# A graph attention kernel on one core: exponentials packed and divided on VectorE, the identity added by TensorE, and the last rows turned without the DMA queue

## Chip, cores and metric

The kernel runs on one core of a Trainium2 chip (trn2). The metric is the device time of one execution in microseconds (us), the median of the timed runs.

## The reference, cut to what matters

There are 128 graphs of 64 nodes with 256 features. Three layers of graph attention and feed-forward work are followed by a linear map with a sum of label biases. L is 3, D is 256, the hidden width is 1024.

```python
h = relu(layernorm(x))
for l in range(3):                                  # layer l
    s = (h @ a_i)[:, :, None] + (h @ a_j)[:, None, :] + b
    s = where(s >= 0, s, 0.2 * s)
    attn = softmax(where(adj + I > 0, s, -inf), axis=-1)
    u = layernorm(h + attn @ h) * g1 + beta1        # (attn + I) @ h
    ff = gelu(u @ W1 + b1) @ W2 + b2
    h = layernorm(u + ff) * g2 + beta2
x = x + h
r = relu(layernorm(x))
out = x + r + r @ (Wl[0] + Wl[1]).T + take(bias, adj).sum(2)
```

## The kernel before, in words

**Tiling.** 512 rows (four tiles of 128 rows, each two graphs) make a group; there are G = 16 groups. A group passes three layers, so there are 48 units. ORDER (line 62) lists for each slot j which layer is next: 48 slots, three layers of different groups interleaved, and at the end four units of layer 1 and four of layer 2 (groups 12 to 15 in slots 44 to 47). All work is written out by hand, per engine, as `body(j)` for j from -3 to 50. One body covers several units in different stages: e = j+3 (input), s = j+2 (scores and exponentials), w = j+1 (mixing, first normalization, turning h), now = j (feed-forward), v = j-1 (end of feed-forward, second normalization), a2 = j-2 and a3 = j-3 (for units that end a group: last normalization and last map). Within a body, c = 0..7 counts the eight chunks of the hidden width. Each engine executes its list in order and waits on semaphores; SyncE (SP) issues all DMAs, in order too.

**Feed-forward.** For each chunk, TensorE's `first_product` (L1055) makes six f16 products of 512 columns (weight high half by activation high and low half, weight low half by activation high half, for two halves of the features). ScalarE applies gelu (L690) and writes the high half in f16 (L694), VectorE the low half `act_lo` (L834). Three chunks later `second_product` (L1063) makes twelve f16 products of 256 columns. The chunk results are held in three PSUM tiles, so `first_product` of chunk c waits for the low half of chunk c-3.

**Softmax.** VectorE makes the scores and subtracts the row maximum (L903 to L912). ScalarE writes the exponentials as two diagonal blocks of 64x64 for each tile into `expd`, a zeroed f32 tile of 128x128 (L734, two instructions on 64 partitions each). VectorE sums the rows (L943), adds row_sum times the identity to each of the four tiles (L946), and squares the sum for the epsilon of the following normalization (L948, L1006), as the probabilities are not divided: the normalization that follows removes the factor. TensorE turns the four tiles (`transpose`, L1095) at c = 0 of the next body, ScalarE copies the result to `pt` (L713), TensorE multiplies it with x (L1111).

**Turning h.** The high half `h_hi` (ScalarE, L723) and the low half `h_lo` (VectorE, L921) are turned by DMA transposes that SP issues (L403) into `ht`; TensorE waits for both ahead of chunk 0 (L1086).

**End of a group.** GpSimd scales the normalized rows and adds the original x, loaded again from memory by SP, to which the last beta was added (L594, L624, L628). VectorE takes statistics (L877), ScalarE normalizes (L753) and writes the high half (L757), VectorE the low half (L936), SP turns both through the DMA queue, TensorE maps them (L1156) and adds the counts of labels (L1158). The counts come from comparisons of the turned adjacency with thresholds (ScalarE's Sign, L703; for the last group VectorE, L927), summed by TensorE with `pick` (L1124), and copied by ScalarE (L708). VectorE makes the result (L964), SP stores it (L507).

## Time and profile before

| | |
|---|---|
| three timed runs | 1303.52 us median (1302.24 to 1303.73) |
| the profiled execution | 1305.3 us |
| its span, first to last instruction | 1303.5 us |
| instructions | 24820 |
| mean granted TensorE clock, as a share of full speed | 0.992 |
| VectorE, ScalarE, GpSimd busy | 88%, 82%, 66% of the span |

The profile gives for every instruction its start, its duration, its line in the kernel, and, where an engine stood idle before it, what ended that idle time. PE is TensorE's matmuls, PEld its weight loads, DVE is VectorE, ACT ScalarE, POOL GpSimd, SPq the instructions with which SyncE issues DMAs. A matmul record includes its latency, so records overlap; the distance from start to start is what one costs.

### The profile page before, as it was taken

The page shows a single profiled execution, that of the slowest core. Times are in us where ns is not written, and L with a number is a line of the kernel's source. Part 1 is how long each engine was busy: PE and PEld are TensorE (multiplying, and loading weights), DVE is VectorE, ACT ScalarE, POOL GpSimd, SP SyncE. Part 2 cuts the span into 40 slices and gives each one's busy share as a digit, 9 for nine tenths or more (in the row PEclk, how much of TensorE's full clock was granted, in tenths as well). Part 3 has the DMA queues.
Part 4 walks back from the last instruction along what each step waited for, and adds up shares of the span by engine and source line. Part 5 has one row for each costly group of instructions (what it writes and reads, how often), then busy time and mean ns, then how long its engine had stood idle before and what let it go on. Part 6 is the DMA issues. An engine that isn't in the chain of part 4 may idle for free.

```text
span 1303.5 us, 24820 instructions
## 1 busy us (share of the span) xinstructions
PE 1243.6 (95%) x8256; PEld 860.6 (66%) x8256; DVE 1146.8 (88%) x3386; ACT 1066.0 (82%) x1735; POOL 857.9 (66%) x1151
## 2 busy tenths in 40 slices
PE   5899999999999999999999999999999999999995
PEld 4566666666766667676666767667676666766664
DVE  6789989998998989989899898989999889888855
ACT  3687888878888978888888888788978887787884
POOL 2446767766776767675776766676766666666773
PEclk9899999999999999999999999999999999999998
DMA  8221221303223131230423114133221311120133
GB/s 286 38 53 33 37 49 34 80 17 74 62 41 99 37 73 38 36 92 17 82 46 73 37 26 101 18 74 70 62 54 17 73 34 34 38 52 18 41 90 105
DMA packets 177678, 76.26 MB, mean 59 GB/s; under 512 B 146128, under 2 KB 173840, under 8 KB 177552
## 3 DMA queue, kind: packets, MB, share of 16 engines
q1 hardware_dynamic: 177552, 74.69, 24.9%
q8 instruction: 65, 1.06, 0.3%
q14 instruction: 61, 0.50, 0.1%
HBM read 32.72 MB, written 8.39 MB: 32 GB/s over the span
## 4 chain that ended last, share of the span: by engine, by line
PE 48%; ACT 18%; DVE 16%; POOL 8%; issue 7%; DMA 1%; SPq 1%; ACTq 0%; POOLq 0%; DVEq 0%
PE ps_h L1059 19%; PE ps_f L1072 18%; PE ps_a L1111 5%; ACT ps_h L690 4%; DVE dots_junk L866 4%; ACT y L739 3%; DVE act_lo L834 3%; POOL rstd L540 2%; POOL hb L584 2%; POOL hb L588 2%; ACT L690 2%; PE ps_a L1156 2%; DVE stats L884 2%; ACT L734 2%; ACT act_hi L694 1%
## 5 line engine op out<-in xcount | busy, mean ns | idle before, releaser
L1059 PE MATMUL ps_h<-ht,w_hi 128*128 128x512 f16 x1536 | 459.7, 381 | 23.5 <-DVE act_lo L834 20.3
L1072 PE MATMUL ps_f<-w_hi,act_hi 128*128 128x256 f16 x1536 | 419.3, 273 | 0.0
L1072 PE MATMUL ps_f<-w_hi,act_lo 128*128 128x256 f16 x1536 | 419.3, 273 | 0.0
L1072 PE MATMUL ps_f<-w_lo,act_hi 128*128 128x256 f16 x1536 | 419.3, 273 | 0.0
L690 ACT ACTIVATE ps_h<-ps_h,b_f 128x512 f32<-128x512 f32 x384 | 252.0, 656 | 159.3 <-PE ps_h L1059 158.1
L834 DVE SCALAR_TENSOR_TENSOR act_lo<-ps_h,act_hi 128x512 f16<-128x512 f32 x384 | 258.5, 684 | 59.1 <-ACT act_hi L694 58.1
L1059 PE MATMUL ps_h<-ht,w_lo 128*128 128x512 f16 x768 | 292.6, 381 | 0.0
L540 POOL TENSOR_TENSOR rstd<-var,half 128x4 f32<-128x4 f32 x128 | 158.6, 1239 | 164.2 <-DVE neg_mean L1007 92.8
L1059 PEld LDWEIGHTS ps_h<-ht,w_hi 128*128 128x128 f16 x1536 | 147.9, 98 | 139.5 <-issue 20.3
L694 ACT ACTIVATE act_hi<-ps_h 128x512 f16<-128x512 f32 x384 | 229.7, 598 | 12.2
L1072 PEld LDWEIGHTS ps_f<-w_lo,act_hi 128*128 128x128 f16 x1536 | 150.5, 98 | 53.4 <-issue 0.3
L1072 PEld LDWEIGHTS ps_f<-w_hi,act_hi 128*128 128x128 f16 x1536 | 150.5, 98 | 48.7 <-issue 0.3
L1072 PEld LDWEIGHTS ps_f<-w_hi,act_lo 128*128 128x128 f16 x1536 | 150.5, 98 | 17.6
L588 POOL TENSOR_TENSOR hb<-hb,c_r 128x256 f32<-128x256 f32 x192 | 146.3, 792 | 3.8
L946 DVE SCALAR_TENSOR_TENSOR expd<-ident,row_sum,expd 128x128 f32<-128x128 f32 x192 | 138.8, 781 | 1.7
L584 POOL TENSOR_TENSOR hb<-h,g_r 128x256 f32<-128x256 f32 x192 | 137.8, 750 | 0.0
L624 POOL TENSOR_TENSOR xs<-y,g_r 128x256 f32<-128x256 f32 x128 | 95.4, 745 | 62.8 <-ACT y L739 62.8
L1059 PEld LDWEIGHTS ps_h<-ht,w_lo 128*128 128x128 f16 x768 | 75.4, 98 | 91.7 <-issue 1.7
L557 POOL TENSOR_TENSOR diag<-delta,s_ij 128x256 f32<-128x256 f32 x48 | 29.5, 614 | 143.3 <-DVE s_ij L866 143.3
L739 ACT ACTIVATE y<-y,shift,rstd 128x256 f32<-128x256 f32 x192 | 104.6, 594 | 12.6 <-POOL shift L542 11.7
L628 POOL TENSOR_TENSOR xs<-xs,beta_r 128x256 f32<-128x256 f32 x128 | 103.0, 805 | 10.0
L866 DVE CUSTOM_DVE_ANT_0 dots_junk<-xs,attn_r,attn_b_r 128x256 f32<-128x256 f32 x192 | 102.0, 531 | 2.6 <-DMA attn_b_r<-in_attn_b 2.5
(105 smaller groups left out, 1987.9 us busy)
## 6 DMA issues: line engine op xcount, KB each, us to landing
x_in<-in_x SPq DMA_DIRECT2D x16, 512.0 KB, 4.7
stage<-in_x SPq DMA_DIRECT2D x16, 512.0 KB, 4.2
out<-stage SPq DMA_DIRECT2D x32, 256.0 KB, 2.2
stage<-in_w SPq DMA_DIRECT2D x6, 1024.0 KB, 8.0
adjt_in<-in_adj_t SPq DMA_DIRECT2D x32, 128.0 KB, 3.3
adj_in<-in_adj SPq DMA_DIRECT2D x16, 128.0 KB, 2.6
attn_r<-in_attn_w SPq DMA_DIRECT2D x1, 768.0 KB, 5.1
ht<-h_hi SPq DMA_TRANSPOSE x48, 3.1
```

Of the source, the lines that this page charges most:

```text
L540: nc.gpsimd.tensor_tensor(rstd[:, ln, :], var[:, ln, :], half[:, :], ALU.pow).then_inc(done, 1)
L584: nc.gpsimd.tensor_tensor(hb[now.j % 2][:, r, :], h[now.j % 2][:, r, :], g1_r[:, now.p, :], ALU.mult).then_inc(hg_ready, 1)
L588: nc.gpsimd.tensor_tensor(hb[now.j % 2][:, r, :], hb[now.j % 2][:, r, :], c1_r[:, now.p, :], ALU.add).then_inc(hb_ready, 1)
L628: nc.gpsimd.tensor_tensor(to[:, r, :], to[:, r, :], rest(r), ALU.add).then_inc(x_ready, 1)
L690: nc.scalar.activation(held[:, :], held[:, :], ACT.Gelu, bias=b1_f[:, now.p, c:c + 1], scale=1.0 / (SA * SW)).then_inc(act_ready, 1)
L694: nc.scalar.activation(act_hi[:, c % RING, :], held[:, :], ACT.Copy, scale=SA).then_inc(act_hi_ready, 1)
L739: nc.scalar.activation(xn[:, r, :], y[:, r, :], ACT.Identity, bias=shift[:, LN_Y, r:r + 1], scale=rstd[:, LN_Y, r:r + 1]).then_inc(xn_read ...
L834: nc.vector.scalar_tensor_tensor(out=act_lo[:, chunk % RING, :], in0=ps_h[(u.j * C + chunk) % HELD][:, :], scalar=SA, in1=act_hi[:, chunk ...
L866: nc.vector.tensor_tensor_reduce(dots_junk[:, i, :], xs[X_OF[s.j]][:, r, :], attn_r[:, s.p, i, :], 1.0 / SA, attn_b_r[:, s.p:s.p + 1] if i ...
L946: nc.vector.scalar_tensor_tensor(out=expd[:, r, :], in0=ident[:, :], scalar=row_sum[:, r:r + 1], in1=expd[:, r, :], op0=ALU.mult, op1=ALU. ...
L1059: mm = nc.tensor.matmul(ps_h[(v.j * C + c) % HELD][:, :], a[:, v.p, k, c * P:(c + 1) * P], ht[v.j % 2][:, b, :, k, :], start=(k == 0 and n ...
L1072: mm = nc.tensor.matmul(ps_f[r // 2][:, r % 2, :], a[:, c % RING, r * P:(r + 1) * P], b[:, v.p, c, :], start=(c == 0 and r % 2 == 0 and n ...
```

## The change

Softmax: ScalarE writes all exponentials of a unit in one instruction into a packed tile `exps` (128x4x64). VectorE sums it, takes the reciprocal, and multiplies into the diagonal blocks of `expd` with two instructions of 64 partitions each. TensorE turns `expd` with `is_transpose=True` and adds the identity to all four tiles with one f16 product of 512 columns.

First product: the two high-by-high and the two low-weight products come ahead of those with the low half of h; the waits for the two DMA transposes are separate.

Start: TensorE makes 24 products of 512 columns on constants ahead of its first work; one more constant (`ident_h`) is set by GpSimd.

End: for the last unit, VectorE makes the residual rows, their statistics and their sums itself (`on_dve`), TensorE turns the last group's normalized rows (instead of the high and low halves through the DMA queue), and VectorE and ScalarE split them out of PSUM. The comparisons for the last group are made in slot 47 in space freed by the weights, their tally stands at (48, 7). For groups 14 and 15 the original x is not loaded again, as it is still in `x_in`; GpSimd adds the last beta at the end of slot 46. For groups that end directly behind each other the second four comparisons on ScalarE move from chunk 1 to chunk 3. SP turns both high parts ahead of the low parts. The diff, cut:

```diff
-                 1: {(2, 0): range(0, 4), (2, 1): range(4, 8)}}
+                 1: {(2, 0): range(0, 4), (2, 3): range(4, 8)}}
...
+        def on_dve(unit):
+            return unit.j == U - 1
+        def end_rows(i):
+            return (ps_h[2][:, :], ps_t[:, :])[i]
+        def again(g):
+            return x_in[g % 2] if g >= G - 2 else x_again
+        def last_x(g):
+            return hb[0] if g == G - 1 else x2[g % 2]
...  SyncE
+            def load_turned_end():
+                sp.wait_ge(second, (SLOT_OF[G - 1, 0] + 1) * 2 * C)
+                for s in range(2):
+                    sp.dma_start(adjt_end[s * N:(s + 1) * N, :], adjt_g[G - 1]).then_inc(adjt_end_loaded, 16)
...
+                if j == U - 2:
+                    load_turned_end()
...
-                if a2.ends():
+                if a2.ends() and a2.group() < G - 1:
...
+                    for i, rows_of, ready in ((0, r_hi, r_hi_ready), (1, r_lo, r_lo_ready)):
...  GpSimd
-                if a2.ends() and now.there():
+                if a2.ends() and v.there():
...
+                if j == U - 2:
+                    for g in (G - 2, G - 1):
+                        pool.wait_ge(in_ready, (g + 1) * R)
+                        add_last_beta(g)
...  ScalarE
+                    if (j, c) == (U + 1, 1):
+                        act.wait_ge(counted, G)
+                        nc.scalar.activation(counts_end, ps_counts_end, ACT.Copy, scale=SL * 2).then_inc(counts_ready, 1)
...
-                        wait(act, p_turned, s.done(1))
-                        wait(act, added, s.done(R))
-                        for i in range(2):
-                            rows = slice(i * N, (i + 1) * N)
-                            nc.scalar.activation(expd[rows, :, rows], shifted[rows, :, :], ACT.Exp, bias=ln_sp[rows, :]).then_inc(exp_ready, 1)
+                        wait(act, normed, s.done(2))
+                        nc.scalar.activation(exps[:, :, :], shifted[:, :, :], ACT.Exp, bias=ln_sp[:, :]).then_inc(exp_ready, 1)
...
-                    if c == (2 if now.there() else 6) and a2.ends():
+                    if c == (2 if v.there() else 6) and a2.ends():
...
+                    if (j, c) == (U + 1, 7):
+                        act.wait_ge(end_turned, 2)
+                        nc.scalar.activation(turned_rows(G - 1)[:, 0, 2:4, :, :].rearrange("p r k i -> p (r k i)"), end_rows(1), ACT.Copy).then_inc(end_hi[1], 1)
...  VectorE
+                    if (j, c) == (U - 1, 4):
+                        dve.wait_ge(adjt_end_loaded, 32)
+                        dve.wait_ge(hidden, (SLOT_OF[G - 1, 1] + 1) * C)
+                        for l in range(LABELS // 2):
+                            nc.vector.tensor_scalar(over_end[:, l, :], adjt_end, labels[:, l:l + 1], 0.5, ALU.is_ge, ALU.subtract).then_inc(over_last, 1)
...
-                        nc.vector.tensor_reduce(row_sum[:, :], expd[:, :, :], AX_X, ALU.add).then_inc(sum_ready, 1)
+                        nc.vector.tensor_reduce(row_sum[:, :], exps[:, :, :], AX_X, ALU.add).then_inc(sum_ready, 1)
                         dve.wait_ge(sum_ready, s.done(1, 1))
-                        for r in range(R):
-                            nc.vector.scalar_tensor_tensor(out=expd[:, r, :], in0=ident[:, :], scalar=row_sum[:, r:r + 1], in1=expd[:, r, :],
-                                                           op0=ALU.mult, op1=ALU.add).then_inc(added, 1)
-                        nc.vector.scalar_tensor_tensor(out=u_eps[:, :], in0=row_sum[:, :], scalar=EPS * SA ** 2, in1=row_sum[:, :],
-                                                       op0=ALU.mult, op1=ALU.mult).then_inc(u_eps_ready, 1)
+                        nc.vector.reciprocal(inv_sum[:, :], row_sum[:, :]).then_inc(inv_ready, 1)
+                        dve.wait_ge(inv_ready, s.done(1, 1))
+                        wait(dve, p_turned, s.done(1))
+                        for i in range(2):
+                            rows = slice(i * N, (i + 1) * N)
+                            nc.vector.tensor_tensor(expd[rows, :, rows], exps[rows, :, :], inv_sum[rows, :].unsqueeze(2).to_broadcast([N, R, N]),
+                                                    ALU.mult).then_inc(normed, 1)
...
+                    if c == 4 and v.there() and on_dve(v):
+                        for r in range(R):
+                            nc.vector.scalar_tensor_tensor(out=last_x(g)[:, r, :], in0=y[:, r, :], scalar=mv[:, LN_Y, r, 0:1],
+                                                           in1=g2_r[:, L - 1, :], op0=ALU.subtract, op1=ALU.mult).then_inc(xg_last, 1)
+                        dve.wait_ge(y_rstd, v.done(2, 1))
+                        for r in range(R):
+                            nc.vector.scalar_tensor_tensor(out=last_x(g)[:, r, :], in0=last_x(g)[:, r, :], scalar=rstd[:, LN_Y, r:r + 1],
+                                                           in1=again(g)[:, r, :], op0=ALU.mult, op1=ALU.add).then_inc(x_last, 1)
...
+                        aggregate(LN_LAST, last_mv, G * R, last_var, scale=SL ** -2)
...  TensorE
+            def keep_busy(n):
+                for _ in range(n):
+                    nc.tensor.matmul(ps_h[1][:, :], pick[:, 0, :], pick[:, 0:ROWS // P, :].rearrange("p l r -> p (l r)"), start=True, stop=True)
...
-                for k in range(K):
-                    for n, (a, b) in enumerate(((w1_hi, 0), (w1_hi, 1), (w1_lo, 0))):
+                for n, (a, b) in enumerate(((w1_hi, 0), (w1_lo, 0), (w1_hi, 1))):
+                    if c == 0 and n != 1:
+                        pe.wait_ge(ht_in[b], v.done(16, 16))
+                    for k in range(K):
...
+            BUSY = {(-BEFORE, 0): 24}
...
-                        pe.wait_ge(added, w.done(R, R))
+                        pe.wait_ge(normed, w.done(2, 2))
                         for r in range(R):
-                            mm = nc.tensor.transpose(ps_t[:, r * P:(r + 1) * P], expd[:, r, :], ident[:, :])
+                            nc.tensor.matmul(ps_t[:, r * P:(r + 1) * P], expd[:, r, :], ident[:, :], start=(r == 0), stop=False, is_transpose=True,
+                                             skip_group_check=True)
+                        mm = nc.tensor.matmul(ps_t[:, :], ident_h[:, :], ident_h[:, :].unsqueeze(1).to_broadcast([P, R, P]), start=False, stop=True,
+                                              skip_group_check=True)
...
+                    if (j, c) == (U, 7):
+                        pe.wait_ge(over_last, LABELS // 2)
+                        for l in range(LABELS // 2):
+                            mm = nc.tensor.matmul(ps_counts_end, pick[:, l, :], over_end[:, l, :], start=(l == 0), stop=(l == LABELS // 2 - 1))
+                        mm.then_inc(counted, 1)
...
+                    if (j, c) in ((U + 1, 3), (U + 1, 5)):
+                        i = (c - 3) // 2
+                        pe.wait_ge(last_norm, (G - 1) * R + 2 * i + 2)
+                        for r in HALVES[i]:
+                            for k in range(K):
+                                mm = nc.tensor.transpose(end_rows(i)[:, ((r % 2) * K + k) * P:((r % 2) * K + k + 1) * P],
+                                                         last_n[:, r, k * P:(k + 1) * P], ident[:, :])
+                        mm.then_inc(end_turned, 1)
```

## Rows read from the trace of the kernel before

**Rows 1.** Page, part 1: busy us (share of the span) x instructions.
```profile
PE 1243.6 (95%) x8256; PEld 860.6 (66%) x8256; DVE 1146.8 (88%) x3386; ACT 1066.0 (82%) x1735; POOL 857.9 (66%) x1151
```
**Rows 2.** Stretch: length, busy us (instructions) of each engine, clock, DMA share, GB/s.
```profile
61.00:1230.00 1169.00, 1142.21 (x7661) 787.64 (x7660) 1057.76 (x3051) 987.18 (x1603) 790.96 (x1051) 1.00 0.23 51
```
**Rows 3.** Waits of TensorE: us in total, times, the longest.
```profile
PE ps_h L1059 <- DVE act_lo L834: 20.3, 30, 2.0
...
PE ps_a L1111 <- ACT pt L713: 6.9, 7, 2.6
```
**Rows 4.** Groups by form: count | busy us, mean ns | idle us before.
```profile
L946 DVE SCALAR_TENSOR_TENSOR expd<-ident,row_sum,expd 128x128 f32<-128x128 f32 x192 | 138.8, 781 | 1.7
L1111 PE MATMUL ps_a<-xs,pt 128*128 128x256 f32 x384 | 94.7, 390 | 7.8 <-ACT pt L713 6.9
L734 ACT ACTIVATE expd<-shifted,ln_sp 64x256 f32<-64x256 f32 x96 | 48.8, 508 | 2.6 <-DVE shifted L912 0.9
L1095 PE MATMUL ps_t<-ident,expd 128*128 128x128 f32 x192 | 29.8, 279 | 0.0
L912 DVE TENSOR_TENSOR shifted<-leaky,row_max 128x256 f32<-128x256 f32 x48 | 20.4, 425 | 1.6
```
**Rows 5.** Timeline of TensorE, two stalls: start, us, instruction [idle before <-releaser].
```profile
606.37 0.59 PE L1059 MATMUL ps_h<-ht,w_hi 128*128 128x512 f16 x2 [0.66 <-DVE act_lo L834]
...
625.92 0.60 PE L1059 MATMUL ps_h<-ht,w_hi 128*128 128x512 f16 x2 [0.79 <-DVE act_lo L834]
```
**Rows 6.** Timelines of ScalarE and VectorE ahead of the first stall.
```profile
604.69 0.60 ACT L694 ACTIVATE act_hi<-ps_h 128x512 f16<-128x512 f32 x1
...
602.45 3.10 DVE L946 SCALAR_TENSOR_TENSOR expd<-ident,row_sum,expd 128x128 f32<-128x128 f32 x4
```
**Rows 7.** Timeline of TensorE, eight products of 512 columns and the next instruction.
```profile
1241.65 1.89 PE L1124 MATMUL ps_a<-stage,pick 128*128 128x512 f16 x8
...
1243.38 0.27 PE L1072 MATMUL ps_f<-w_hi,act_hi 128*128 128x256 f16 x1
```
**Rows 8.** Timelines of TensorE and SyncE at the start, last the chain of waits.
```profile
14.87 1.19 PE L1139 MATMUL ps_t<-diag,blocks 128*128 128x256 f32 x2 [14.87 <-POOL diag L557]
15.85 6.83 PE L1051 MATMUL ps_f<-beta_c,stage 128*128 128x1 f32 x32
...
38.80 1.03 PE L1059 MATMUL ps_h<-ht,w_hi 128*128 128x512 f16 x2 [3.01 <-DMA ht<-h_lo]
...
46.58 4.26 PE L1051 MATMUL ps_f<-beta_c,stage 128*128 128x1 f32 x32
...
34.22 1.36 SPq L403 DMA_TRANSPOSE ht<-h_hi  x1
...
35.64 3.12 DMA ht<-h_lo
```
**Rows 9.** Stretch at the end: columns as in rows 2.
```profile
1281.00:1282.00 1.00, 0.00 (x0) 0.00 (x0) 0.77 (x2) 1.00 (x4) 0.92 (x2) 0.80 0.00 0
```
**Rows 10.** Timelines of TensorE, VectorE, ScalarE, GpSimd at the end.
```profile
1274.24 0.38 PE L1156 MATMUL ps_a<-wl_hi,rt 128*128 128x256 f16 x2
...
1277.30 1.89 PE L1124 MATMUL ps_h<-stage,pick 128*128 128x512 f16 x8
...
1272.35 0.16 DVE L849 TENSOR_SCALAR neg_mean<-mv 128x4 f32<-128x4 f32 x1
...
1275.21 1.41 DVE L839 BATCH_NORM_STATS2 stats<-y 128x6 f32<-128x256 f32 x4
...
1299.41 1.44 DVE L964 SCALAR_TENSOR_TENSOR stage<-ps_a,x 128x512 f32<-128x512 f32 x2 [4.08 <-DMA out<-stage]
...
1272.23 2.55 ACT L703 ACTIVATE stage<-adjt_in,thresholds 128x512 f16<-128x512 int32 x4
...
1290.00 1.10 ACT L753 ACTIVATE stage<-x,shift,rstd 128x256 f32<-128x256 f32 x2 [4.66 <-DMA rt<-r_lo]
...
1287.67 1.54 POOL L540 TENSOR_TENSOR rstd<-var,half 128x4 f32<-128x4 f32 x1 [3.71 <-DVE neg_mean L849]
```

More of the change, by code:

```diff
@@ L168, in gnn_block @@
         ident = sb("ident", [P, P])
+        ident_h = sb("ident_h", [P, P], F16)
         ln_sp = sb("ln_sp", [P, 1])
@@ L295, in gnn_block @@
         h_lo_ready = sem("h_lo_ready")
-        ht_in = sem("ht_in")
+        ht_in = [sem(f"ht_in{i}") for i in range(2)]
         hg_ready = sem("hg_ready")
@@ L325, in gnn_block @@
         rt_in = [sem(f"rt_in{i}") for i in range(2)]
+        end_turned = sem("end_turned")
+        end_hi = [sem(f"end_hi{i}") for i in range(2)]
+        end_lo = [sem(f"end_lo{i}") for i in range(2)]
         over_ready = sem("over_ready")
@@ L478, in body @@
                     load_again(now.group())
-                if v.ends() and v.apart() == 1:
+                if v.ends() and v.apart() == 1 and v.group() < G - 2:
                     load_again(v.group())
-                if v.ends() and v.apart() == 1:
+                if v.ends() and v.apart() == 1 and v.group() < G - 1:
                     load_turned(v.group())
+                if j == U - 2:
+                    load_turned_end()
                 if w.there():
@@ L588, in body @@
                         nc.gpsimd.tensor_tensor(hb[now.j % 2][:, r, :], hb[now.j % 2][:, r, :], c1_r[:, now.p, :], ALU.add).then_inc(hb_ready, 1)
[L589 removed]
+                if v.ends() and v.apart() == 1 and v.group() < G - 2:
                     g = v.group()
                     pool.wait_ge(x_again_loaded, g * 16 + 16)
[L593 to L594 removed]
+                    add_last_beta(g)
                 if v.there():
@@ L597, in body @@
                     scale_and_shift(LN_Y, y_rstd, v.done(2, 1))
-                if a2.ends() and not now.there():
+                if a2.ends() and not v.there():
                     g = a2.group()
+                    pool.wait_ge(last_norm, g * R)
                     pool.wait_ge(last_var, g * 2 + 2)
@@ L609, in body @@
                     pool.wait_ge(rows_scaled, 2)
-                if v.there():
+                if v.there() and not on_dve(v):
                     if v.p < L - 1:
@@ L957, in body @@
                         nc.vector.tensor_scalar(off[n % OFFS][:, :, :], adj_f[:, :, :], 0.0, MASKED, ALU.is_le, ALU.mult).then_inc(off_ready, 1)
-                    for i in ((c - 6,) if now.there() and c >= 6 else range(2) if not now.there() and c == (6 if v.there() else 7) else ()):
+                    for i in ((c - 6,) if now.there() and c >= 6 or j == U + 1 and c >= 6 else range(2) if not now.there() and c == 7 else ()):
+                        if j == U + 1:
+                            dve.wait_ge(end_turned, i + 1)
+                            high, low = (turned_rows(G - 1)[:, a, 2 * i:2 * i + 2, :, :].rearrange("p r k i -> p (r k i)") for a in range(2))
+                            if i == 0:
+                                nc.vector.tensor_scalar(high, end_rows(i), 1.0, None, ALU.mult).then_inc(end_hi[i], 1)
+                            dve.wait_ge(end_hi[i], 1)
+                            nc.vector.scalar_tensor_tensor(out=low, in0=end_rows(i), scalar=1.0, in1=high, op0=ALU.mult,
+                                                           op1=ALU.subtract).then_inc(end_lo[i], 1)
                         if not a3.ends():
@@ L1115, in body @@
                         prepare(j + 2)
-                    if c == 7 and a2.ends():
+                    if c == 7 and a2.ends() and a2.group() < G - 1:
                         g = a2.group()
```

141 lines of the change are left out of this document (68 added, 73 removed).

## The prediction

> **What bounds the kernel now.** I read the page's busy shares first. TensorE is busy 1243.6 us, 95% of the span, VectorE 88%, ScalarE 82% [rows 1]. A busy share is no bound by itself, so the second view is the busy time by stretches. From 61 to 1230 us, the stretch in which units of the feed-forward part follow each other, TensorE is busy 1142.21 of 1169 us at granted clock 1.00: it stands still for 26.8 us only [rows 2]. So in the middle TensorE's own work sets the time, and whatever the change does for another engine can give back at most these 26.8 us. The third view says who ends those pauses: over the whole run 20.3 us in 30 waits for the low half of an activation from VectorE, and 6.9 us in 7 waits for the turned probabilities that ScalarE copies out of PSUM [rows 3]. What is left lies ahead of 61 us and behind 1230 us, where TensorE waits on chains through every engine.
>
> The profiled execution took 1305.3 us, 1.8 us more than its span of 1303.5. The median of the three timed runs is 1303.52, so I take the differences off the span and call the result the median.
>
> **The change, part by part.**
>
> *The identity as a product.* The four turns per unit are one matmul record each (192 for 48 units, 29.8 us), while the four plain f32 products of a unit are two records each (384) [rows 4]. I read from this that the turns were already in transposing mode, and they stay at their price. New is one f16 product of 512 columns behind them. Eight of that shape start at 1241.65 and the next instruction starts at 1243.38: 0.216 us each [rows 7]. 48 units times 0.216 is 10.4 us on the bounding engine, with nothing to hide it. Its weight load lies under the turns. The bounds are 0.11 us, if half of it overlapped the turns, and 0.43 us at the low clock, so 5 to 12 us over the run (low clock in the first two units only). I take 10.4.
>
> The Trainium skill, TensorE: Matmul & The Clock Gate, "Back-to-back issue gap", gives about 131 ns per 512-column matmul as the sustained rate of a stream of weight load and matmul, and 216 ns as the isolated gap. By 131 ns the identity would cost 6.3 us and the sum would come out 4 us lower. The trace has 216 ns in the middle of a stream, and I stay with it.
>
> *VectorE's softmax tail.* Out go four scale-and-add of 128x128 at a mean of 781 ns, 2.9 us per unit [rows 4]; the sum reads half the columns; a small operation becomes a reciprocal. In come two multiplications with a broadcast operand, on 64 partitions and 256 elements. The nearest row is the subtraction of the row maximum: the same form, 425 ns [rows 4]. If they were slowed as the removed ones are they would take some 0.8 to 0.9 us each. So VectorE is relieved of 1.3 to 2.4 us per unit. None of this shortens TensorE's work; it counts only in the stalls.
>
> *One exponential for two.* ScalarE loses one instruction of 508 ns per unit [rows 4]. Each of the two had 256 elements on 64 partitions; the new one has 256 on 128, and I take the same 0.51 us for it.
>
> *What the stalls give back.* Take the stall at 606.37 (0.66 us) [rows 5]. ScalarE had delivered the high half at 604.69 + 0.60 = 605.29, and VectorE came free of its four scale-and-adds at 602.45 + 3.10 = 605.55 [rows 6]. The two chains end 0.26 us apart. VectorE's relief of 1.3 us or more alone would give 0.26; with ScalarE 0.51 earlier as well the stall shrinks by 0.51, and ScalarE is late next. Whether VectorE gains 1.3 or 2.4 does not matter here. The other kind of stall, at 625.92 (0.79 us) [rows 5], ends a run of VectorE work that began with a wait for ScalarE, and gets the 0.51 only. 37 waits times 0.51 would be 18.9, but about ten are shorter than 0.51, and the means are 0.68 and 0.99 us [rows 3]. I take 15 us. Lower bound 5 (each pulled-forward stall shows up again behind the next), upper bound all 26.8. The middle is then 10.4 - 15 = -4.6 us, between -22 and +7.
>
> *The order inside the first product.* The products that need only the high half of h come first. In steady state nobody waits for these transfers. At the start TensorE does: the high transfer is issued at 34.22, the low one at 35.64 and lands 3.12 us later, and the first product starts at 38.80 [rows 8]. With the same 3.12 us the high half is there at 37.3, and four products at 0.43 fill the time to 38.8. That is -1.4 us.
>
> *24 products ahead of everything.* They start when the constants are set, near 5.2 us, into time in which TensorE waited until 14.87 [rows 8]. At 0.43 us each they end at 15.5 at the latest, 0.6 us into the critical chain; if the clock rises on the way, near 12.5. They may leave it high for the block of 32 one-column products, 6.83 us at the first place and 4.26 at the place at 46.58 where the clock was up [rows 8]. The block is on the chain to the first unit. So +0.6 to -2.6, plus up to 1.8 in the products behind it. But after 1279.2 the clock fell within 2.4 us of idling (0.80 in the microsecond from 1281) [rows 9], and here it idles some 2 us and then runs one-column products, so I take half of the block, -1.3, and +0.2 for the identity. The head is -2.5 us, between -6 and +0.5.
>
> *The last rows.* The feed-forward work ends at 1274.24 in both kernels, give or take the shift [rows 10]. Before, the last normalization starts on ScalarE at 1290.00 and the result is computed by 1300.85; the store takes 2.65 more [rows 10]. After: statistics of y as before to 1276.6, small operations to 1277.6, four scale operations (0.43 each, by the 425 ns form) to 1279.3, four more to 1281.0, statistics (1.41, as the row at 1275.21) to 1282.4, aggregation 0.8, GpSimd's power 1.5 as at 1287.67 and a small product 0.3 [rows 10]: 1285.0, 5 us earlier. But ScalarE must first have taken the last tally, and that tally stands in TensorE's queue behind the one of the group before, whose last four comparisons were moved behind that group's normalization and take 2.55 us [rows 10]. The statistics of that group were done at 1272.5; I give them 0.9 us of delay for the additions below and 1.4 for GpSimd, so the normalization and its high halves run from 1274.8 for 3.4 us (four rows at 0.55 and two copies at 0.6). I get 1280.7 for the comparisons, and 16 products for both tallies: 3.5 us at the high clock, 6.8 at the low one. TensorE has then idled 3.4 us since its maps ended at 1277.3, longer than the 2.4 above, so I take a mixed 5.4 and start the last normalization at 1286.2 or a little later. From there: 1.1 for two rows, 0.5 turning, then four half maps of 1.53 us ((1277.30 - 1274.24)/2) with 0.5 turning between, 0.69, and 2.65 for the store: 11.6 us, end 1297.8, with 0.5 us for waits between them 1298.3. The tail is -5.2 us. All at the high clock with no queueing it ends at 1295.5 (-8); with low-clock maps at 1302 (-1.5). Eight additions of GpSimd are moved into unit 46: they delay the normalization of group 13 by some 3 us, which ScalarE and VectorE take up, since TensorE needs those chunks two steps later. VectorE's eight comparisons in unit 47 (3.3 us) have the same cover; without it they would cost up to 2 us.
>
> Sum: -2.5 - 4.6 - 5.2 = -12.3 us, so 1291.
>
> **Rivals.**
> A, the stalls go altogether, because VectorE's 2.4 us put it ahead for good. For it: VectorE is the last releaser of 20.3 of the us [rows 3]. Against: ScalarE ended only 0.26 us before it. The sum becomes -2.5 + 10.4 - 26.8 - 5.2 = -24, time 1280.
> B, the middle is a wash and the tail meets the low clock: the recovered time equals the identity's 10.4, head -1.4, tail -3: 1299.
> C, slower: the stalls sit on latencies that the change does not touch (table loads, PSUM copies), so next to nothing of the 26.8 comes back and the identity stays on the engine that sets the time: +10.4 - 1.4 - 3 = +6, 1309. It is slower than before as soon as under 6 us of the stalls are recovered.
> D, the 24 products do not change the clock: 1.5 us off the forecast, inside its range.
>
> **How the numbers follow.** Forecast (1285 to 1297, D in it) 0.60, A 0.15, B 0.15, C 0.10. The likeliest gives 1291. The range from 1282 to 1300 holds the forecast, the near half of A and most of B. A measurement can tell about 0.2% (2.6 us) from no change: under 1300.9 is faster, over 1306.1 slower. Faster takes the forecast, A and over half of B, 0.84; the same takes the rest of B and a part of C, 0.09; slower 0.07.
>
> **What would show it.** In the profile after: one more matmul record per unit on TensorE with 0.216 us to the next start; TensorE's idle time between 61 and 1230 us near 12 us, not 27; the waits for the activation's low half under 10 us; VectorE's busy time down by some 60 to 115 us; the multiplications near 425 ns (wrong if near 0.85); the first product of the feed-forward part near 36 us instead of 38.8; the last normalization starting some 12 us after the feed-forward work ends, where it was 15.8. I am wrong if the idle time in the middle stays above 20 us, or if the tail behind the feed-forward work is not shorter by 3 us or more.

## The result and the profile after

The changed kernel takes 1290.76 us (median of 4 runs, 1289.99 to 1293.06), beside 1303.11 for the kernel before in the same session: ratio 0.9909, interval 0.9891 to 0.9926. A second session gave 1291.31 beside 1303.81, ratio 0.9903 (0.989 to 0.9915). The forecast was 1291, with a range from 1285 to 1297. Its total holds; several of the steps under it do not. The executions of one kernel can differ by more than a small edit is worth (the twelve of the kernel in which VectorE copies, below, fall into six from 1303.5 to 1304.9 and six from 1308.0 to 1311.1), and a trace shows one of them.

First the page's span and busy time, as [rows 1]:

```profile
span 1288.7 us, 24776 instructions
...
PE 1254.1 (97%) x8336; PEld 867.3 (67%) x8336; DVE 1075.6 (83%) x3295; ACT 1035.4 (80%) x1682; POOL 862.9 (67%) x1149
```

Then the view of the stretch in which feed-forward units follow each other, as [rows 2]:

```profile
core 0: us, PE busy (x) PEld busy (x) DVE busy (x) ACT busy (x) POOL busy (x), PEclk, DMA share, GB/s
61.00:1217.00 1156.00, 1140.70 (x7657) 789.44 (x7656) 981.11 (x2950) 955.07 (x1551) 795.95 (x1047) 1.00 0.24 51
```

TensorE is busy longer than before over the span (1254.1) although the run is shorter. In the middle it stands still for 1156 - 1140.7 = 15.3 us, where it was 26.8. The waits of TensorE (for [rows 3]) and, behind them, one of VectorE:

```profile
PE ps_h L1122 <- DVE act_lo L880: 8.6, 11, 1.8
...
PE ps_a L1178 <- ACT pt L756: 4.7, 4, 2.6
...
DVE act_lo L880 <- ACT act_hi L734: 109.9, 92, 3.6
```

Before, that wait of VectorE was 58.1 us, the last number of this line of the page:

```profile
L834 DVE SCALAR_TENSOR_TENSOR act_lo<-ps_h,act_hi 128x512 f16<-128x512 f32 x384 | 258.5, 684 | 59.1 <-ACT act_hi L694 58.1
```

The groups that the change brought (for [rows 4]; busy time, mean ns of one, idle before):

```profile
L991 DVE TENSOR_TENSOR expd<-exps,inv_sum 64x256 f32<-64x256 f32 x96 | 67.0, 698 | 3.2
...
L955 DVE TENSOR_TENSOR shifted<-leaky,row_max 128x256 f32<-128x256 f32 x48 | 20.5, 427 | 1.6
...
L774 ACT ACTIVATE exps<-shifted,ln_sp 128x256 f32<-128x256 f32 x48 | 24.4, 508 | 1.4 <-DVE shifted L955 0.9
```

The packed exponential costs what one of the two did. The multiplications cost 698 ns, not the 425 of the subtraction above them.

The timeline of TensorE at the counterparts of the two stalls of [rows 5] (606.37 and 625.92 before):

```profile
598.66 0.59 PE L1122 MATMUL ps_h<-ht,w_hi 128*128 128x512 f16 x2
...
618.32 0.60 PE L1122 MATMUL ps_h<-ht,w_hi 128*128 128x512 f16 x2 [0.79 <-DVE act_lo L880]
```

The first kind is gone (no bracket); the second is as long as before, 0.79 us, and comes back every third unit.

Start times read from the timelines split the span into three parts. "Middle" runs from the first feed-forward product of the second unit to that of the last; "tail" from the start of the first product behind the feed-forward work (1274.24 before, 1264.25 after) to the end of the span. All in us.

| kernel | second unit starts | middle | tail | span |
|---|---|---|---|---|
| before | 68.16 | 1176.53 | 29.25 | 1303.5 |
| after | 63.63 | 1170.62 | 24.50 | 1288.7 |
| difference | -4.5 | -5.9 | -4.75 | -14.8 |
| forecast | -2.5 | -4.6 | -5.2 | -12.3 |

The parts add up to -15.2; the last unit, which is in none of them, takes 0.4 us longer. The profiled executions differ by 14.8 us and the medians by 12.4; the split is of the former.

Both middles hold one stretch at half clock (granted clock 0.50 from 272 to 274 us before, 0.56 and 0.59 from 290 to 294 us after). In the trace of the kernel with the softmax part alone (below) there is none, and the unit concerned takes 28.29 us there instead of 29.89 in the changed kernel: it cost 1.6 us there. Two traces of the changed kernel differ as well: the second unit starts at 63.63 and at 63.98, and the tail is 24.50 and 25.73 us.

### The profile page after: what moved, and what is told of

The parts are those of the page before. It is cut to its first block, busy times and chain, and to the rows that moved or that the text cites. A ratio compares the mean times of both kernels' runs of the same rounds, so it can differ in the third digit from the quotient of the medians.

```text
span 1288.7 us, 24776 instructions
## 1 busy us (share of the span) xinstructions
PE 1254.1 (97%) x8336; PEld 867.3 (67%) x8336; DVE 1075.6 (83%) x3295; ACT 1035.4 (80%) x1682; POOL 862.9 (67%) x1149
## 4 chain that ended last, share of the span: by engine, by line
PE 62%; DVE 16%; ACT 12%; issue 6%; POOL 5%; ACTq 0%; POOLq 0%; DVEq 0%
PE ps_f L1135 24%; PE ps_h L1122 24%; PE ps_a L1178 5%; DVE dots_junk L912 3%; ACT ps_h L730 3%; DVE act_lo L880 3%; ACT y L779 3%; PE ps_a L1238 3%; ACT L730 2%; PE ps_a L1191 1%; DVE stats L927 1%; POOL rstd L573 1%; DVE stats L885 1%; POOL hb L621 1%; PE ps_t L1159 1%
## 5 line engine op out<-in xcount | busy, mean ns | idle before, releaser
L880 DVE SCALAR_TENSOR_TENSOR act_lo<-ps_h,act_hi 128x512 f16<-128x512 f32 x384 | 258.8, 684 | 110.7 <-ACT act_hi L734 109.9
L573 POOL TENSOR_TENSOR rstd<-var,half 128x4 f32<-128x4 f32 x128 | 154.5, 1207 | 183.7 <-DVE neg_mean L895 177.4
L1122 PE MATMUL ps_h<-ht,w_lo 128*128 128x512 f16 x768 | 229.3, 380 | 0.0
L1135 PEld LDWEIGHTS ps_f<-w_lo,act_hi 128*128 128x128 f16 x1536 | 150.4, 98 | 58.1 <-issue 0.3
L659 POOL TENSOR_TENSOR xs<-y,g_r 128x256 f32<-128x256 f32 x128 | 98.3, 768 | 41.2 <-ACT y L779 41.2
L779 ACT ACTIVATE y<-y,shift,rstd 128x256 f32<-128x256 f32 x188 | 101.8, 590 | 11.0 <-POOL shift L575 10.6
L912 DVE CUSTOM_DVE_ANT_0 dots_junk<-xs,attn_r,attn_b_r 128x256 f32<-128x256 f32 x192 | 105.1, 547 | 2.1 <-ACT xs L710 2.1
L935 DVE SCALAR_TENSOR_TENSOR y<-ps_f,hb 128x512 f32<-128x512 f32 x96 | 61.8, 685 | 52.2 <-PE ps_f L1135 52.1
```

The lines of the kernel that those rows point to most:

```text
L573: nc.gpsimd.tensor_tensor(rstd[:, ln, :], var[:, ln, :], half[:, :], ALU.pow).then_inc(done, 1)
L659: nc.gpsimd.tensor_tensor(to[:, r, :], xn[:, r, :], g2_r[:, v.p, :], ALU.mult).then_inc(xg_ready, 1)
L779: nc.scalar.activation(xn[:, r, :], y[:, r, :], ACT.Identity, bias=shift[:, LN_Y, r:r + 1], scale=rstd[:, LN_Y, r:r + 1]).then_inc(xn_read ...
L880: nc.vector.scalar_tensor_tensor(out=act_lo[:, chunk % RING, :], in0=ps_h[(u.j * C + chunk) % HELD][:, :], scalar=SA, in1=act_hi[:, chunk ...
L912: nc.vector.tensor_tensor_reduce(dots_junk[:, i, :], xs[X_OF[s.j]][:, r, :], attn_r[:, s.p, i, :], 1.0 / SA, attn_b_r[:, s.p:s.p + 1] if i ...
L1122: mm = nc.tensor.matmul(ps_h[(v.j * C + c) % HELD][:, :], a[:, v.p, k, c * P:(c + 1) * P], ht[v.j % 2][:, b, :, k, :], start=(k == 0 and n ...
```

## The experiments

Ratios are to the kernel before on the same chip in the same group of runs. The changed kernel stands at 0.9909 and 0.9903. The first group had four.

**Identity product left out** (the diagonal ones are missing from the result):

```
-  nc.tensor.matmul(ps_t[:, r*P:(r+1)*P], expd[:, r, :], ident, start=(r == 0), stop=False, is_transpose=True, ...)
-  mm = nc.tensor.matmul(ps_t, ident_h, ident_h broadcast over R, start=False, stop=True, ...)
+  mm = nc.tensor.matmul(ps_t[:, r*P:(r+1)*P], expd[:, r, :], ident, start=True, stop=True, is_transpose=True)
```

> The changed kernel without the product that adds the identity (so the probabilities lack it). Theory 1, the product stands on TensorE's path and hides nothing: 48 x 0.216 us less, so 1281 us against 1290.8 of the changed kernel (-9.5 to -10.5). Theory 2, its time was cover for the other engines' latency and the stalls grow when it goes: -5 us or less, and the time lost between starts of matmuls in the middle rises from 25 us to 30 or more.

Measured: 1286.61 us, ratio 0.9872 (0.9856 to 0.9888). TensorE's 48 products of 0.216 us are 10.4 us, of which 4 to 5 came back (4.4 in the middle, by the traces; the intervals of the ratios alone allow 2 to 8). Its waits:

```profile
PE ps_h L1122 <- DVE act_lo L880: 9.1, 11, 2.0
PE ps_a L1175 <- ACT pt L756: 7.6, 14, 2.8
```

Waits for pt went from 4 to 14. From the 23rd unit to the 26th (598.66 to 675.63 in the changed kernel, 597.58 to 674.11 here) three units became 0.44 us shorter, not 0.65, and stayed so in every later period: two of three units end 0.21 us earlier, and the third, which holds the stall, gives nothing. So the identity costs less than its own duration, since what it delays was partly late anyway. This is the second theory: the time lost between starts of products in the middle grows by 5.5 us.

**Two exponentials again**, everything else of the change kept:

```
-  nc.scalar.activation(exps, shifted, ACT.Exp, bias=ln_sp)
+  for rows in the two halves of 64 partitions:
+      nc.scalar.activation(exps[rows], shifted[rows], ACT.Exp, bias=ln_sp[rows])
```

> The changed kernel with the exponentials in two instructions of 64 partitions again (0.51 us more for ScalarE per unit), VectorE's relief kept. Theory 1, ScalarE and VectorE both ended the stalls, 0.26 us apart, so either alone brings most of them back: +4 to +8 us (1295 to 1299). Theory 2, VectorE alone set them: within 1.5 us of 1290.8.

Measured: 1303.46 us, 0.9996 (0.9988 to 1.0005). One ScalarE instruction of 0.5 us per unit gives back the whole gain of the change, 11 to 12 us by the ratios, which is more than either theory allowed. TensorE's timeline at the same places:

```profile
606.19 0.61 PE L1124 MATMUL ps_h<-ht,w_hi 128*128 128x512 f16 x2 [0.32 <-DVE act_lo L882]
...
611.08 1.99 PE L1180 MATMUL ps_a<-xs,pt 128*128 128x256 f32 x8 [0.16 <-ACT pt L756]
...
626.02 0.61 PE L1124 MATMUL ps_h<-ht,w_hi 128*128 128x512 f16 x2 [0.78 <-DVE act_lo L882]
```

The stall of the first kind is back, the second has not changed. The middle is 8.8 us longer than in the changed kernel (1179.39), and some 10 like for like, since this trace has no stretch at half clock near 290 us. The second unit starts 4.3 us later, at 67.88: from 40 to 44 us the granted clock is 0.50 where the changed kernel has 0.87, and from 52 to 56 it is 0.60 instead of 1.00.

**VectorE loaded** with three more scale-and-adds per unit ahead of the multiplications:

```
+  for r in range(3):
+      nc.vector.scalar_tensor_tensor(idle_t, ident, row_sum[:, r:r+1], ident, ALU.mult, ALU.add)
```

> The changed kernel with three scale-and-adds of 128x128 per unit that write a scrap tile, ahead of the two multiplications: VectorE's relief is taken back (0.88 us each, 2.6 us per unit), ScalarE's kept. Theory 1 (both chains): +4 to +8 us (1295 to 1299). Theory 3, ScalarE's half microsecond was what mattered: within 1.5 us of 1290.8.

Measured: 1294.06 us, 0.9926 (0.9913 to 0.994). The added group:

```profile
L993 DVE SCALAR_TENSOR_TENSOR idle_t<-ident,row_sum 128x128 f32<-128x128 f32 x144 | 98.1, 681 | 5.1
```

and the new wait in TensorE's timeline:

```profile
601.92 0.61 PE L1128 MATMUL ps_h<-ht,w_hi 128*128 128x512 f16 x2 [1.22 <-DVE act_lo L882]
```

98 us more on VectorE cost 2 to 3 us by the ratios, between the two theories (in the traces the second unit starts 2.2 us later and the middle is 3.8 us longer, while the tail, without a stretch at half clock in this one, is 1.5 us shorter); 24 us more on ScalarE cost 11 to 12. Here a stall of the first kind (1.22 us) comes back, and the one of the second kind behind it is gone: a late TensorE gives the other engines time to catch up, so the stalls of one period are not independent.

**The softmax part alone on the kernel before** (old tail, old order in the first unit, no 24 products):

```
 kernel before
+ packed exponential, reciprocal and two multiplications
+ turns as an accumulation with the identity behind them
```

> The kernel before with the softmax part of the change alone (packed exponentials, reciprocal, two multiplications, identity product); order of the first product, start and end as before. Theory 1: the middle's -5.9 us and nothing at either end, 1297 (1296 to 1298.5). Rival, the ends need the softmax part too (its shorter chain at the start): 1295 or less.

Measured: 1295.59 us, 0.9944 (0.9932 to 0.9957). The softmax is worth 7.3 us by the ratio, head and tail edits together the remaining 5. That lies between the theory and its rival: the middle is 7.7 us shorter than before, of which up to 1.6 is the stretch at half clock that this trace lacks, and the second unit starts at 65.06, 3.1 us earlier than before. The trace has the tail at 29.94 us, against 24.50 in the changed kernel.

The second group took the head and the tail.

**Without the 24 products:**

```
-  BUSY = {(-BEFORE, 0): 24}
+  BUSY = {}
```

> The changed kernel without the 24 products at the start. Theory 1, they left the clock at 2.4 GHz for most of the first block of 32 one-column products (4.71 us instead of 6.83) and gave 1.5 to 2 us: 1292.5 (1291.8 to 1293.2). Rival, the start gained by the earlier inputs and the shorter softmax chain alone: within 0.5 us of 1290.8.

**Old order in the first product, both waits ahead of it:**

```
-  for n, (a, b) in enumerate(((w1_hi, 0), (w1_lo, 0), (w1_hi, 1))):
-      if c == 0 and n != 1: pe.wait_ge(ht_in[b], ...)
-      for k in range(K):
+  if c == 0: pe.wait_ge(ht_in[0], ...); pe.wait_ge(ht_in[1], ...)
+  for k in range(K):
+      for n, (a, b) in enumerate(((w1_hi, 0), (w1_hi, 1), (w1_lo, 0))):
```

> The changed kernel with the old order inside the first product and one wait for both transfers of h. Theory 1: the first product of the run starts 1.4 us later and nothing changes in the middle, 1292.2. Rival, the order also covers late low halves in the middle: 1293.5 or more.

Measured: 0.9913 (0.9902 to 0.9925) and 0.9911 (0.9896 to 0.9926). Both are near their first theory, but neither can be told from the changed kernel by time. So a later run undid both.

**Both undone together:**

> Both edits of the head are undone together: the 24 products on a constant are left out and the first feed-forward unit goes back to its old order, with both waits ahead of it. The rest of the change stays. Theory 1 (the forecast's step: order 1.4 us and 24 products 1.3 us, each a gain that stands by itself, and each could cover the other when only one was undone): the ratio to the kernel before goes from 0.991 to 0.993 or 0.9935, +2.5 to +3.5 us. Theory 2 (the head's gain came with the softmax, because the second stretch at half clock, 50 to 57 us before, got shorter; the two edits move the first product but not the end of the unit): less than 1 us of difference from the changed kernel on the same chip.

Measured: 1293.34 us, 0.9913 (0.9899 to 0.9927), beside the changed kernel once more:

> The changed kernel itself once more, on the chip and beside the runs of before that the other kernels of this group are measured with. 0.991 again, within 0.0015; its difference from the kernel with the plain head is what the two edits of the head are worth.

1291.31 us, 0.9903 (0.989 to 0.9915). The difference is 1.3 us by the ratios, with an interval that holds 0 and 2.5; the times do not settle it. The traces say more. TensorE's timeline of the kernel with both undone, from the first work to the first feed-forward product:

```profile
15.37 6.83 PE L1107 MATMUL ps_f<-beta_c,stage 128*128 128x1 f32 x32
24.26 3.78 PE L1179 MATMUL ps_a<-xs,pt 128*128 128x256 f32 x8 [0.69 <-ACT pt L756]
...
38.83 1.01 PE L1123 MATMUL ps_h<-ht,w_hi 128*128 128x512 f16 x2 [3.11 <-DMA ht<-h_lo]
```

and of the changed kernel:

```profile
5.55 7.70 PE L1114 MATMUL ps_h<-pick 128*128 128x512 f16 x24 [5.55 <-POOL wl_eye L548]
...
14.83 4.71 PE L1107 MATMUL ps_f<-beta_c,stage 128*128 128x1 f32 x32
...
22.61 3.78 PE L1178 MATMUL ps_a<-xs,pt 128*128 128x256 f32 x8 [0.69 <-ACT pt L756]
...
35.95 1.01 PE L1122 MATMUL ps_h<-ht,w_hi 128*128 128x512 f16 x2 [1.88 <-DMA ht<-h_hi]
```

The block of 32 takes 4.71 us instead of 6.83, and the first product starts at 35.95 instead of 38.83. With the new order but no 24 products it starts at 37.63: 1.7 us for the products and 1.2 for the order, where the forecast had 1.3 and 1.4. With the products and the old order it starts at 37.99, which splits the same 2.9 us into 0.85 and 2.0; the sum is firm, the split is not. The second unit starts at 66.51 with both undone. That is still 1.65 us ahead of before, and came with the softmax part: from 52 to 56 us the granted clock is 0.78 there and was 0.50 before. The trace of the softmax part alone, with the same head, has 1.00 there and 3.1 us, so this part of the gain differs from one execution to the next.

**The last group's tally one chunk earlier, with a semaphore of its own:**

```
-  if (j, c) == (U, 7):  ... mm.then_inc(counted, 1)
+  if (j, c) == (U, 6):  ... mm.then_inc(end_counted, 1)
```

> The changed kernel with the last group's tally in front of the tally of the group before it, right behind the maps (it has been ready for long). Theory 1, the last normalization waits for that tally's copy: it starts 1.6 us earlier, but TensorE now idles longer ahead of it, and if the clock falls to 1.2 GHz the maps give 1 to 3 us back: between -1.6 and +1.5 us. Rival, GpSimd's power is last there anyway: within 0.3 us in the start of the last normalization.

Measured: 0.9901 (0.9889 to 0.9913): no difference. The trace shows why. The last normalization starts at 1275.06, 10.0 us behind the feed-forward work (1265.06) instead of 11.62, as the first theory said; but the turns and maps behind it now meet a granted clock of 0.61 (1276 to 1280 us), and the tail is 24.54 us.

**The same, and 14 products on constants while TensorE waits for the last normalization:**

```
-  BUSY = {(-BEFORE, 0): 24}
+  BUSY = {(-BEFORE, 0): 24, (U + 1, 2): 14}
```

> As the run before, with 14 products of 512 columns on constants between the tallies and the turning of the last rows. Theory 1: the clock is at 2.4 GHz through the last turns and maps, and the earlier start of the normalization is kept: -1.6 us against 1290.8, 1289.2. Rival, the filling products stand in the way of the turns: 1290.8 or more.

Measured: 1288.93 us, 0.9883 (0.9869 to 0.9898), tail 22.94 us, 1.6 shorter than the changed kernel's. The granted clock of the changed kernel there is 0.96, 0.50 and 0.69 in three stretches of two microseconds from 1268 on, after TensorE ran out of work at 1267.4; the kernel with the fill has 1.00 throughout. So the earlier normalization is kept, as its first theory said.

**VectorE adds the identity while it copies**, in place of ScalarE's copy and TensorE's product:

```
-  nc.scalar.activation(pt, ps_t, ACT.Copy)
+  nc.vector.tensor_tensor(pt, ps_t, ident broadcast over R, ALU.add)   # ahead of low_part(v, C - 1)
-  four turns in transposing mode and the identity product
+  four turns
```

> The identity is added by VectorE while it moves the turned probabilities out of PSUM (one two-input instruction of 128x512 a unit, in place of ScalarE's copy of the same size), and TensorE's identity product of 512 columns (48 x 0.216 = 10.4 us by the rows of before) is gone. Theory 1 (the two kinds of stall follow ScalarE's queue: it is relieved of another 0.6 us a unit, while VectorE has gaps of over 1 us ahead of this place): the product's time comes back in full and the stalls do not grow, -8 to -11 us against the changed kernel. Theory 2 (the identity product also covered waits, as taking it out alone gave 4.8 us of 9.9; and VectorE, 83% busy, pays 0.7 us a unit more ahead of act_lo and of the products' input): -1 to -5 us, with more idle time of TensorE ahead of the feed-forward products. Theory 3 (VectorE's queue becomes the bound there): +2 us or more.

Measured: 1306.46 us, 1.0024 (1.0011 to 1.0038), 15 us slower than the changed kernel, although TensorE lost 10.4 us of work and ScalarE 28.6, while VectorE gained 32.7:

```profile
PE ps_a L1178 <- DVE pt L1057: 20.9, 14, 4.6
PE ps_h L1125 <- DVE act_lo L878: 13.9, 11, 1.5
```

The copy stands behind whatever VectorE has in its queue. At the start that is 4.45 us (42.75 to 47.20) of weight splitting, scaling and dot products: the mix starts after 4.57 us of waiting, at 47.94, the granted clock is 0.50 from 48 to 60 us, and the second unit starts at 75.45, 11.8 us later than in the changed kernel. The middle is 7.2 us longer. The trace is of an execution of 1309.88 us, 3.4 above the median, and its middle holds two stretches at half clock, so these two differences are above what the median pays. In the steady stretch the three units from 617.40 to 694.52 take 77.12 us, against 76.97: the product's 0.65 us is gone and came back as waiting. The third theory stands: the place in the queue decides, not the sum of work. Most of the price is paid in the first third of the units; in the steady stretch it is 0.15 us per three units.

**Where the second kind of stall comes from.** The stall at 618.32 stands ahead of chunk 6 of its unit. With three PSUM tiles, chunk 6 waits for the low half of chunk 3. ScalarE's timeline in the changed kernel, with the high half of chunk 3 at 613.89, and VectorE's:

```profile
608.01 0.66 ACT L730 ACTIVATE ps_h<-ps_h,b_f 128x512 f32<-128x512 f32 x1 [2.69 <-PE ps_h L1122]
...
611.35 1.06 ACT L800 ACTIVATE r_hi<-stage 128x1024 f16<-128x1024 f32 x1
...
613.89 0.60 ACT L734 ACTIVATE act_hi<-ps_h 128x512 f16<-128x512 f32 x1
...
617.13 0.60 ACT L734 ACTIVATE act_hi<-ps_h 128x512 f16<-128x512 f32 x1
```

```profile
597.73 0.69 DVE L880 SCALAR_TENSOR_TENSOR act_lo<-ps_h,act_hi 128x512 f16<-128x512 f32 x1 [1.12 <-ACT act_hi L734]
599.89 0.69 DVE L880 SCALAR_TENSOR_TENSOR act_lo<-ps_h,act_hi 128x512 f16<-128x512 f32 x1 [1.46 <-ACT act_hi L734]
...
615.90 1.75 DVE L979 TENSOR_TENSOR r_lo<-stage,r_hi 128x1024 f16<-128x1024 f32 x1
617.58 0.68 DVE L880 SCALAR_TENSOR_TENSOR act_lo<-ps_h,act_hi 128x512 f16<-128x512 f32 x1
```

ScalarE runs without a pause from 608.01 to 617.73, but it is not what TensorE waits for: the high half of chunk 3 is ready at 613.89 + 0.60 = 614.49, and VectorE takes it up only at 617.58, 3.1 us later. VectorE has no pause above 0.04 us from 599.89 on, and the last thing in that run is r_lo, 1.75 us. The run from its last gap to this low half lasts 17.7 us, and it lasted as long before (607.48 to 625.18). The exponential and VectorE's own share of the softmax lie ahead of it, and VectorE's gain there went into the gaps of 1.12 and 1.46 us. One unit in three carries a group's last normalization with its r_hi and r_lo. The last experiment moves r_hi and r_lo into gaps (on top of the early tally with fill):

```
 # ScalarE, chunk 2 of the unit:
-  normalize four tiles; r_hi <- last_n
+  normalize four tiles
 # ScalarE, chunk 1 of the next unit:
+  nc.scalar.activation(r_hi, last_n, ACT.Copy)
 # VectorE: r_lo from chunk 4 of the unit to chunk 2 of the next
 # SP: the two transposes ahead of the next unit's h, in the next unit
```

> The kernel with the early tally and the filled tail, and in addition, for ten groups in the middle, ScalarE's copy r_hi (1.06 us, 1024 elements) leaves the queue between the third and the fourth chunk of the unit behind the group's end and comes after the second chunk of the next unit, where ScalarE stands still for 3.04 us (634.35 in the trace of the changed kernel); VectorE's r_lo (1.75 us) follows into a gap of 1.91 us there, and the two transposes with it. Theory 1 (the stalls that the change left, 0.79 us at 618.32 and every third unit, are set by the run of ScalarE's queue since its last gap at 608.01, and by r_lo ahead of act_lo; the exponential lies ahead of that gap, so relieving it could not help): the stalls of this kind vanish in the middle, -6 to -8 us against the early tally with fill alone (0.9883), ratio about 0.983. Theory 2 (the stall moves to a later chunk of the same unit or to the place where the copy went): the same idle time of TensorE elsewhere, within 1.5 us of 0.9883. Theory 3 (the transposes come too late for the maps of the same unit): +2 us or more, with waits for rt.

Measured: 1281.48 us, 0.9825 (0.9811 to 0.9838). It was eight groups, not ten, and the eight stalls of TensorE ahead of chunk 6 in them are gone. The middle is 1163.01 us against 1170.87 in the kernel it was built on, 7.9 us or 0.98 per place. Of TensorE's waits the one that the forecast counted, and the view of the middle as in the result:

```profile
PE ps_h L1141 <- DVE act_lo L894: 2.3, 3, 1.8
```

```profile
61.00:1217.00 1156.00, 1146.96 (x7710) 795.13 (x7708) 976.24 (x2967) 960.20 (x1562) 798.67 (x1058) 1.00 0.23 51
```

VectorE's timeline has, for chunk 3 of the same unit:

```profile
615.11 0.68 DVE L894 SCALAR_TENSOR_TENSOR act_lo<-ps_h,act_hi 128x512 f16<-128x512 f32 x1
```

Idle time in the middle falls to 9.0 us, and the waits for act_lo from 11 to 3. This is the best version: 22.8 us under the kernel before, and by the ratios 10 to 11 us under the changed one. The gain is that of the expectation's first theory. Of its two reasons the traces bear out VectorE's: with r_lo gone from ahead of it the low half of chunk 3 starts at 615.11, while its high half had 3.1 us to spare in the changed kernel, so what r_hi freed on ScalarE was not needed for it. The two moves were not run apart.

## Why the prediction's total was right, and which steps were wrong

**The identity: the price of one right, "nothing to hide it" wrong.** The spacing behind it is 0.216 us in the stream of the changed kernel too. Leaving it out gave 4 to 5 us, not 10.4, as the waits for pt and act_lo grow when TensorE runs ahead.

**Multiplications at 425 ns: wrong.** They took 698 ns. The forecast took the price of a form on 128 partitions and named 0.8 to 0.9 as the other case; the mean lies between, as it is a mixture of both. In the trace of the changed kernel the 16 of the 96 that lie beside GpSimd's large two-input instructions for about half their time or less took 416 to 423 ns, and the 69 that lie almost wholly beside them 662 to 940. Two pairs as examples: two took 0.87 us at 618.32 in the last experiment, where GpSimd had ended at 618.08 and began again at 618.86; two took 1.54 us at 620.57 in the changed kernel, while GpSimd multiplied from 620.23 on. By the Trainium skill, SBUF — State Buffer, "Who interferes with whom", a VectorE instruction with two inputs in SBUF meets a GpSimd instruction that reads SBUF at a shared read interface, and one of them waits. The multiplications agree with it. The subtraction ahead of the exponential, which has two such inputs as well, does not: 30 of its 48 lie almost wholly beside GpSimd's work, and its mean is still 427 ns (one took 542). Why it is spared stays open. The error had little weight: 98 us of extra load on VectorE cost 2 to 3.

**"Each stall shrinks by 0.51": wrong in both kinds, right in the sum.** The stalls gave back 15.8 us (from spacings between the starts of products, 41.0 to 25.2 us above nominal) where 15 was forecast. But the first kind, 0.66 us, went altogether, and the second kept its 0.79 where it was to get 0.51 less.

For the first kind the step that failed is the addition. By the forecast's own rows VectorE was 0.26 us behind ScalarE, so with VectorE out of the way and ScalarE 0.51 earlier the low half can come 0.77 us earlier, more than the stall of 0.66; the forecast credited 0.51. In the changed kernel VectorE does wait for ScalarE there (1.12 us ahead of 597.73), and with the two exponentials back 0.32 us of the stall are back. The delay that the identity product puts on TensorE is not needed for it: without the product the unit takes 23.44 us, 0.21 less than its 23.65 with it, and has no stall either, though TensorE loses 0.2 us more at the second kind of stall there.

For the second kind the chain was read rightly (VectorE's run begins with a wait for ScalarE, and the exponential stands ahead of it), and the step that failed is treating this stall by itself. VectorE's run does begin earlier, 24.88 us behind the start of the unit before instead of 25.36, which is about the exponential's 0.51. But TensorE, freed of the first stall, is through that unit in 23.65 us instead of 24.25, so it meets the same run of 17.7 us as late as before. What shortens this stall is work taken out of the run, as the last experiment shows. Rival A had the outcome for the first kind and rival C that for the second, and neither its mechanism: VectorE's relief alone leaves 0.32 us of the first, and the second sits on r_lo, not on table loads or PSUM copies.

**The waits.** For act_lo 8.6 us, under 10 as said. Idle time in the middle 15.3, where near 12 was said. VectorE's wait for ScalarE nearly doubled (58.1 to 109.9 us): VectorE was relieved more than needed, and its gain stands there as idle time.

**The head: the two edits right, the total under-sized.** First product 35.95 (said: near 36). The two edits are 2.9 us in the traces, forecast 2.7. The other 1.65 us came from a shorter stretch at half clock in the first unit, which the forecast did not have. The clock did not stay high as hoped: the 24 products shortened the block of 32 by 2.1 us and left granted clocks of 0.50 from 18 to 36 us behind them.

**The tail: right.** The last normalization starts 11.62 us behind the feed-forward work (said 12, was 15.76); the tail is 4.75 us shorter (said 5.2), and 3.5 in the second trace of the changed kernel. The clock fell in the tally, as said; filling it gave 1.6 us.

So that the total came out within half a microsecond is luck: errors of opposite sign met in it. Of the two kinds of stall one shrank by more than the 0.51 credited and one by nothing; the head gave 2 us more and the middle 1.3 more than forecast; and the profiled execution of before, off whose span the differences were taken, was 2.2 us over the median of before, while that of the changed kernel was at its median.

## What to carry to other kernels

Before you credit a saving to a stall, find which engine delivered last, for the very chunk that is waited for, and follow its run back to its last gap. What is saved ahead of that gap helps only if the waiting engine does not come earlier by as much; what stands inside the run is what to move. Taking r_lo (1.75 us on VectorE, together with r_hi on ScalarE) out of the run gave 0.98 us each time, where 0.51 us saved ahead of it left the stall as it was. The place is worth more than the amount: removing 28.6 us of ScalarE's work by a copy in the wrong place of VectorE's queue cost 15. Work added to an engine at 97% busy can cost less than its duration, here about half (4 to 5 of 10.4 us), where that engine would have waited for the next step anyway; measure the net price by leaving the work out.

## What the runs showed of the hardware

- The granted clock and the speed of the products disagree in the head. In the kernel with both head edits undone the granted clock reads 1.00 from 16 to 36 us, and eight f32 products take 3.78 us at 24.26; in the changed kernel it reads 0.50 (18 to 36 us), and the same eight take 3.78 at 22.61. At full speed they take 1.99 (611.08 in the kernel with two exponentials). The durations decide, not the granted clock. The Trainium skill, TensorE: Matmul & The Clock Gate, "Part 1: The HAM clock gate", says that the clock events of a trace on this chip are not fully to be trusted; these rows agree.
- Stretches at half clock stand at different places in the traces: in the kernel with two exponentials the granted clock rose between 44 and 48 us instead of 40 and 44, which is worth most of the 4.3 us at the start of its second unit. That the 0.5 us on ScalarE moved the stretch is argued from one trace of each; the kernel with the load on VectorE has no second stretch in the head, and that with the softmax part alone none near 290 us. Where two traces can be compared, a stretch cost 1.6 us (the unit near 290 us).
- Idle time in the view understates a stall by 0.16 us: the product at 618.32 starts 0.95 us later than its spacing wants, and the view has 0.79, since the record of the one before it reaches past its turn.
